# The last layer's state brought to nodes by DMA transposes and a GpSimd add instead of TensorE products

## The diff under test

The DMA transposes now follow the fifth layer too, on the same tiles. POOL adds the two turned parts into a new SBUF tile `h_nodes`, and DVE reads that tile where it read `b_q`. The eight products and their semaphore are gone, and their wait for the turned adjacency moved to the sums. The waits that guard `state_parts` and `node_parts` between groups are replaced, and the step tables are new throughout.

```diff
--- before.py
+++ after.py
@@ -43,32 +43,34 @@
 
 AT_LAYER = dict(
 
-    hidden_r_hi=6, hidden_r_lo=8, agg_of_hi=7, agg_of_lo=8, input_r=15, input_n=19, hidden_n=20, gate_z=27,
-
-    agg_hi=12, sigmoid_r=20, sigmoid_z=30, tanh=29, state_hi=37,
-
-    agg_lo=8, reset=17, add_input=19, z_state=25, mix=26, new_state=27, edges=33,
-
-    state_lo=33,
-
-    flip_hi=22, flip_lo=27,
+    hidden_r_hi=2, hidden_r_lo=12, agg_of_hi=3, agg_of_lo=7, input_r=14, input_n=14, hidden_n=15, gate_z=23,
+
+    agg_hi=15, sigmoid_r=21, sigmoid_z=31, tanh=30, state_hi=38,
+
+    agg_lo=10, reset=15, add_input=15, z_state=26, mix=26, new_state=27, edges=38,
+
+    state_lo=38,
+
+    flip_hi=34, flip_lo=38,
 )
 AT_TAIL = dict(
 
-    back=3, sums=24, gram=29, mean_sq=32, rows=39, chunk0=35, chunk1=44, chunk2=49, chunk3=54,
-    project0=66, project1=74, project2=77, project3=82, turn_adj=63,
-
-    spread1=12, spread0=23, relu1=21, sums_hi=28, copy_rows=38, sigmoid0=44, sigmoid1=47, sigmoid2=56, sigmoid3=60,
-    hi0=52, hi1=60, hi2=71, hi3=73, node_hi0=35,
-
-    x1=0, stats1=1, seen1=1, moments1=4, sums_lo=24, gram_prod=24,
-    mean_sq_read=26, norm0=35, norm1=38, norm2=50, norm3=52, out=83, stats0=9, seen0=12, moments0=13,
-    norm0_in=24, node_lo0=36, add_epsilon=58,
-
-    silu0=36, silu1=36, silu2=49, silu3=65, x1_b2=21, pow1=11, pow_ms=26, pow0=17, lo0=46,
-    lo1=51, lo2=70, lo3=70, state0=62,
-
-    load_adj=13, load_res=55, load_x=49, store=93, flip_first=57,
+    sums=16, gram=25, mean_sq=27, rows=31, chunk0=30, chunk1=38, chunk2=47, chunk3=53,
+    project0=69, project1=74, project2=75, project3=79, turn_adj=60,
+
+    spread1=18, spread0=24, relu1=24, sums_hi=26, copy_rows=39, sigmoid0=45, sigmoid1=48, sigmoid2=57, sigmoid3=65,
+    hi0=50, hi1=60, hi2=67, hi3=81, node_hi0=35,
+
+    x1=3, stats1=6, seen1=9, moments1=10, sums_lo=20, gram_prod=25,
+    mean_sq_read=26, norm0=29, norm1=39, norm2=51, norm3=53, out=81, stats0=11, seen0=12, moments0=13,
+    norm0_in=25, node_lo0=37, add_epsilon=60,
+
+    silu0=39, silu1=41, silu2=55, silu3=70, x1_b2=27, pow1=20, pow_ms=35, pow0=23, lo0=54,
+    lo1=59, lo2=71, lo3=76, state0=56,
+
+    load_adj=43, load_res=28, load_x=55, store=113, flip_first=46,
+
+    join_state=9,
 )
 
 
@@ -178,6 +180,7 @@
         ln_shift = one("ln_shift", [GRAPHS])
         xin, x1 = ln_in
 
+        h_nodes = one("h_nodes", [COLS])
         node0_parts = one("first_node_parts", [2, COLS], F16)
         state0_parts = one("first_state_parts", [2, COLS], F16)
         state0 = one("first_state", [COLS])
@@ -232,7 +235,7 @@
         state0_parts_ready, state0_ready = sem("state0_parts_ready"), sem("state0_ready")
 
         adj_turned, adjT_ready = sem("adj_turned"), sem("adjT_ready")
-        back_done, x1_ready, x1b2_ready = sem("back_done"), sem("x1_ready"), sem("x1b2_ready")
+        joined, x1_ready, x1b2_ready = sem("joined"), sem("x1_ready"), sem("x1b2_ready")
         sums_done, sums_hi, sums_ready, sums_lo = (sem("sums_done"), sem("sums_hi"),
                                                    sem("sums_ready"), sem("sums_lo"))
         gram_done, gprod_ready, ms_done = sem("gram_done"), sem("gprod_ready"), sem("ms_done")
@@ -349,11 +352,13 @@
             flip_first(0)
 
             def layer(s, n, l, q):
-                if at_layer(q, "flip_hi") and l < LAYERS - 1:
-
+                if at_layer(q, "flip_hi"):
+
+                    if l == 0 and n > 0:
+                        sp.wait_ge(joined, order(s, n - 1) + 1)
                     sp.wait_ge(h_hi[s], LAYERS * n + l + 1)
                     flip(s, HI, node_hi[s])
-                if at_layer(q, "flip_lo") and l < LAYERS - 1:
+                if at_layer(q, "flip_lo"):
                     sp.wait_ge(h_lo[s], LAYERS * n + l + 1)
                     flip(s, LO, node_lo[s])
 
@@ -419,12 +424,23 @@
 
             def layer(s, n, l, q):
                 if at_layer(q, "state_lo"):
+                    if l == 0 and not (isinstance(n, int) and n == 0):
+
+                        pool.wait_ge(node_lo[s], 16 * LAYERS * n)
                     pool.wait_ge(h_hi[s], LAYERS * n + l + 1)
                     pool.tensor_tensor(state_parts[s][:, LO, :], state[s][:, :], state_parts[s][:, HI, :],
                                        ALU.subtract).then_inc(h_lo[s], 1)
 
             def tail(s, n, q, nxt):
                 m = order(s, n)
+                if at(q, "join_state"):
+
+                    if not (isinstance(m, int) and m == 0):
+                        pool.wait_ge(x1_ready, m)
+                    pool.wait_ge(node_hi[s], 16 * LAYERS * (n + 1))
+                    pool.wait_ge(node_lo[s], 16 * LAYERS * (n + 1))
+                    pool.tensor_tensor(h_nodes[:, :], node_parts[s][:, HI, :], node_parts[s][:, LO, :], ALU.add)\
+                        .then_inc(joined, 1)
                 if at(q, "x1_b2"):
 
                     pool.wait_ge(xout_ready, m + 1)
@@ -516,7 +532,7 @@
                 if at_layer(q, "state_hi"):
                     if l == 0 and not (isinstance(n, int) and n == 0):
 
-                        act.wait_ge(back_done, order(s, n - 1) + 1)
+                        act.wait_ge(node_hi[s], 16 * LAYERS * n)
                     act.wait_ge(h_ready[s], k)
                     act.activation(state_parts[s][:, HI, :], state[s][:, :], ACT.Copy).then_inc(h_hi[s], 1)
 
@@ -716,11 +732,11 @@
                 m = order(s, n)
                 if at(q, "x1"):
 
-                    dve.wait_ge(back_done, m + 1)
+                    dve.wait_ge(joined, m + 1)
                     dve.wait_ge(xres_loaded, 16 * m + 16)
                     first = order(s, n) * GRAPHS
                     for g in range(GRAPHS):
-                        ins = dve.scalar_tensor_tensor(out=x1[:, g, :], in0=b_q[:, g * P:(g + 1) * P],
+                        ins = dve.scalar_tensor_tensor(out=x1[:, g, :], in0=h_nodes[:, g * P:(g + 1) * P],
                                                        scalar=maskT[:, bass.ds(first + g, 1)], in1=xres[:, g, :],
                                                        op0=ALU.mult, op1=ALU.add)
                     ins.then_inc(x1_ready, 1)
@@ -872,11 +888,11 @@
                     if l == 0:
                         pe.wait_ge(edges_ready[s], n + 1)
                     else:
-                        pe.wait_ge(node_hi[s], 16 * ((LAYERS - 1) * n + l))
+                        pe.wait_ge(node_hi[s], 16 * (LAYERS * n + l))
                     aggregate(b_a[s], nodes, HI, edges[s])
                 if at_layer(q, "agg_of_lo"):
                     if l > 0:
-                        pe.wait_ge(node_lo[s], 16 * ((LAYERS - 1) * n + l))
+                        pe.wait_ge(node_lo[s], 16 * (LAYERS * n + l))
                     aggregate(b_a[s], nodes, LO, edges[s]).then_inc(agg_done[s], 1)
                 if at_layer(q, "input_r"):
                     pe.wait_ge(agg_hi[s], k)
@@ -898,8 +914,7 @@
 
             def tail(s, n, q, nxt):
                 m = order(s, n)
-                if at(q, "back"):
-
+                if at(q, "sums"):
 
                     if nxt is not None:
                         pe.wait_ge(adjT_ready, m + STREAMS)
@@ -907,16 +922,6 @@
 
                         pe.wait_ge(adjT_ready, COUNT)
                         pe.wait_ge(normed_ready, CHUNKS * m)
-                    pe.wait_ge(h_hi[s], LAYERS * n + LAYERS)
-                    pe.wait_ge(h_lo[s], LAYERS * n + LAYERS)
-                    for g in range(GRAPHS):
-                        for part in (HI, LO):
-                            ins = pe.matmul(b_q[:, g * P:(g + 1) * P], state_parts[s][:, part, g * P:(g + 1) * P],
-                                            ident16[:, :], start=(part == HI), stop=(part == LO))
-                    ins.then_inc(back_done, 1)
-                if at(q, "sums"):
-
-
                     pe.wait_ge(adjT_ready, m + 1)
                     for g in range(GRAPHS):
                         pe.wait_ge(norm_ready[1], GRAPHS * m + g + 1)
```

## What the kernel has to compute

```python
def L0(x, adj, mask, weight, w_ih, w_hh, b_ih, b_hh):      # five layers
    A = (adj != 0); h = x
    for l in range(5):
        m = einsum('bnd,de->bne', h, weight[l])
        agg = einsum('bij,bid->bjd', A, m)
        h = gru_cell(agg, h, w_ih, w_hh, b_ih, b_hh)
    return h * mask[..., None]

def L1(x, adjacency, epsilon, W1, b1, rms_weight, W2, b2):
    agg = epsilon * x + einsum('bnm,bmd->bnd', adjacency, x)
    h = silu(rmsnorm(agg @ W1 + b1, rms_weight))
    return h @ W2 + b2

h = relu(layernorm(x)); x = x + L0(h, adj, nodemask, ...)
h = relu(layernorm(x)); x = x + L1(h, adj, ...)
```

## The kernel as it stood

| what | value |
| --- | --- |
| median of 3 runs (1106.1 to 1107.76) | 1107.39 us |
| the profiled execution, and its span | 1104.17 us, 1102.0 us |
| PE, DVE busy over the span | 1036.3 us (94%), 967.8 us (88%) |
| ACT, POOL busy over the span | 770.6 us (70%), 668.7 us (61%) |
| one DMA transpose of one part (128 x 512), x256: issue to landing, median | 2.4 us |
| DMA queues, share of the 16 engines | 31.2% |
| identity products (line 914) | x256, 219 ns each by the records |
| idle of PE before line 914, largest causes | issue 5.4 us, 9 times; POOL `state_parts` 3.9 us, once |

### Its profile

How to read it: one execution, slowest core, us unless ns; L and a number is a source line. 1 busy time by engine, 2 the same in 40 slices (tenths; PEclk the granted TensorE clock), 3 DMA queues, 4 the chain that set the end, 5 groups by cost and what they waited for, 6 DMA issues and landing times.

```text
span 1102.0 us, 21498 instructions
## 1 busy us (share of the span) xinstructions
PE 1036.3 (94%) x7250; PEld 591.1 (54%) x7250; DVE 967.8 (88%) x2106; ACT 770.6 (70%) x1416; POOL 668.7 (61%) x616
## 2 busy tenths in 40 slices
PE   5678999999999999999999999999999999999875
PEld 4234555555555555555555555555555555555443
DVE  5378999999999999999999999999999999998642
ACT  2256777777777777778777777787777777877642
POOL 1123656666666666667676666676666666766554
PEclk8699999999999999999999999999999999999976
DMA  5123344233323332333233323332333233432110
GB/s 126 39 51 67 75 77 87 56 74 74 86 67 81 81 82 57 79 68 86 67 81 81 80 58 75 73 86 67 81 81 78 60 72 75 82 63 54 43 29 20
DMA packets 245238, 77.66 MB, mean 70 GB/s; under 512 B 177232, under 2 KB 244944, under 8 KB 245200
## 3 DMA queue, kind: packets, MB, share of 16 engines
q1 hardware_dynamic: 245200, 77.19, 31.2%
HBM read 26.81 MB, written 8.39 MB: 32 GB/s over the span
## 4 chain that ended last, share of the span: by engine, by line
PE 51%; issue 13%; DVE 13%; POOL 12%; ACT 5%; DMA 3%; SPq 1%; POOLq 0%; DVEq 0%
PE b_g L836 28%; PE b_a L836 5%; PE b_p L965 4%; PE b_q L836 4%; POOL state_parts L423 3%; PE b_a L847 3%; POOL active L445 3%; POOL active_parts L449 2%; DVE ln_out L650 2%; PE b_q L923 2%; DVE b_a L695 2%; POOL rms L439 2%; DVE reset_hn L681 1%; DVE nmix L701 1%; DMA node_parts<-state_parts 1%
## 5 line engine op out<-in xcount | busy, mean ns | idle before, releaser
L836 PE MATMUL b_g<-state_parts,w_state 128*128 128x512 f16 x1152 | 324.7, 381 | 11.2 <-DVE reset_hn L681 7.1
L836 PE MATMUL b_g<-agg_parts,w_agg 128*128 128x512 f16 x960 | 242.7, 382 | 9.4 <-ACT agg_parts L502 7.7
L423 POOL TENSOR_TENSOR state_parts<-state,state_parts 128x512 f16<-128x512 f32 x160 | 185.7, 1160 | 69.1 <-ACT state_parts L521 67.9
L445 POOL TENSOR_TENSOR active<-normed,sigm 128x512 f32<-128x512 f32 x128 | 163.1, 1274 | 90.7 <-ACT sigm L544 90.7
L836 PEld LDWEIGHTS b_g<-state_parts,w_state 128*128 128x128 f16 x1152 | 102.7, 100 | 102.9 <-DVE reset_hn L681 21.7
L521 ACT ACTIVATE state_parts<-state 128x512 f16<-128x512 f32 x160 | 100.7, 629 | 80.8 <-DVE state L707 79.9
L836 PEld LDWEIGHTS b_g<-agg_parts,w_agg 128*128 128x128 f16 x960 | 92.4, 98 | 120.8 <-DVE agg_parts L675 10.9
L449 POOL TENSOR_TENSOR active_parts<-active,active_parts 128x512 f16<-128x512 f32 x128 | 147.3, 1162 | 0.5 <-ACT active_parts L548 0.5
L681 DVE SCALAR_TENSOR_TENSOR reset_hn<-b_g,hn_bias,rgate 128x512 f32<-128x512 f32 x160 | 119.6, 748 | 22.1 <-PE b_g L836 19.7
L514 ACT ACTIVATE ncand<-npre,bih_in 128x512 f32<-128x512 f32 x160 | 115.0, 719 | 26.4 <-DVE npre L688 26.4
L836 PE MATMUL b_a<-agg_parts,w_agg 128*128 128x512 f16 x480 | 131.7, 384 | 0.0
(11 more groups left out here) (115 smaller groups left out, 1735.4 us busy)
## 6 DMA issues: line engine op xcount, KB each, us to landing
xin<-in_x_dram SPq DMA_DIRECT2D x32, 256.0 KB, 3.2
adj_in<-in_adj_dram SPq DMA_DIRECT2D x32, 256.0 KB, 3.2
xres<-in_x_dram SPq DMA_DIRECT2D x32, 256.0 KB, 3.5
out_dram<-xout SPq DMA_DIRECT2D x32, 256.0 KB, 2.5
node_parts<-state_parts SPq DMA_TRANSPOSE x256, 2.4
w_in<-in_L_gnn_W_dram SPq DMA_DIRECT2D x2, 256.0 KB, 4.5
first_state_parts<-first_node_parts SPq DMA_TRANSPOSE x32, 3.8
gru_in<-in_L_gnn_weight_dram SPq DMA_DIRECT2D x1, 320.0 KB, 3.3
```

The costliest lines, as they stand in the source:

```text
L423: pool.tensor_tensor(state_parts[s][:, LO, :], state[s][:, :], state_parts[s][:, HI, :], ALU.subtract).then_inc(h_lo[s], 1)
L445: pool.tensor_tensor(active[c][:, :], normed[c][:, :], sigm[c][:, :], ALU.mult)\
L836: ins = pe.matmul(out[:, :], w[:, wp, g * P:(g + 1) * P], parts[:, ap, :], start=(first and k == 0), stop=(last and k == len(which) - 1))
```

## Forecast, written ahead of the run

The prediction took PE to bound the middle of the kernel, with DVE close behind. From 1107.4 us it took 10 us for the removed products and added 2.4 us at the end, giving 1099 us, range 1088 to 1109.

## On the chip

Change in run time: +6.6%.

The changed kernel takes 1179.72 us (median of 4 runs, 1176.0 to 1184.27) against 1106.74 us before (4 runs). The ratio is 1.0664, 95% interval 1.062 to 1.0708. Spread over 32 groups, the 73 us are 2.28 us per group.

The account below looks back on a forecast made before the run.

Parts of the forecast that it names:

- DVE does the same four operations from SBUF: In each group, DVE's four `x1` operations read SBUF instead of bank b_q; no added time was counted for them.
- PE bounds the middle, with DVE close behind: Over the middle of the kernel, PE is busy 693.08 and DVE 662.09 of 700 us, at the full granted clock.
- The products give back 0.45 us per group: Removing eight products per group frees about 0.45 us of PE, 14 us in 32 groups, of which 10 us come through.
- POOL and the DMA queues can carry the join and the transposes: Added are 64 transposes on queues 31.2% busy and a 1.16 us add per group on POOL, busy 462.77 of 700 us.
- At the end 2.4 us are lost: In the last group, low part's end to `x1` takes 3.6 us instead of 1.2, lost once with nothing to hide it.
- The other side: Rival: the new path reaches `x1` late, DVE stands about 0.6 us per group, about 1116 us; chance of slower 0.14.
- The sums: The forecast's closing arithmetic: 1107.4 - 10 + 2.4, rounded to 1099 us; the rival's total was about 1116 us.

## Looking back

### Why the prediction was wrong

It forecast 1099 us (1088 to 1109), faster, and the kernel takes 1179.72 us, slower by 6.6%. The main cause: `x1`, the four DVE operations of a group that add the input to the last layer's state, now has both tensor inputs in SBUF and is held up by POOL's instructions, which makes some 60 of the 73 us; with `x1` reading PSUM and the rest of the change in place the kernel took 1118.83 us. Point by point:

- **DVE does the same four operations from SBUF: the step that failed.** They were priced as before, at no added cost. Their input moved from PSUM to SBUF while the other one was in SBUF already, and from then on each operation that began while a POOL instruction ran was held until that instruction ended. In a middle group two of the four are held to about 1.25 us and two keep 0.35 us, a mean of 796 ns in place of 344: 1.81 us per group. In all, the operations keep DVE busy for 88.0 us in place of 36.0, 52 us more. Shown in three ways. With that one operand of the kernel before taken from SBUF (the input tile in place of the state), and nothing else changed, it took 1197.83 us against 1104.49. With POOL held until `x1` is done, the changed kernel took 1120.33 us and a group's four operations 1.14 us. With the products put back and `x1` reading PSUM, while the rest of the change and the wait for the join stayed, it took 1118.83 us. The Trainium skill, page "SBUF — State Buffer", section "Who interferes with whom", has the rule: "A DVE instruction with two SBUF inputs contends with a GpSimd instruction that reads SBUF". It adds that a DVE instruction with at most one SBUF input, outside the modes that use two ports, doesn't. The trace agrees in both halves: 344 to 796 ns for `x1`, 748 to 747 ns for `reset_hn` with one input in PSUM, of which no record exceeds 757 ns though 66 of 102 began while POOL ran an instruction.
- **PE bounds the middle, with DVE close behind.** Half right. PE was 99% busy by its records, but DVE stood at 662 of 700 us, and the cost landed there. Once `x1` grew, `agg_parts`, which DVE's order puts behind it, came late, and PE waited 46.9 us in 700. In seven groups between 170 and 950 us the granted clock then fell to 0.50 as well, which made such a group 35.20 us long where its neighbour took 33.57; the prediction had the full clock throughout.
- **The products give back 0.45 us per group, 0.3 to 0.35 of it as time.** The time didn't come. With POOL held, the kernel without products has PE busy for 683.90 us in 700; the kernel with them and the same wait for the join has 691.84. Per group that is 0.36 us of PE, somewhat less than the 0.45, and it appears as idle time, since the one took 1120.33 us and the other 1118.83. The hold on POOL differs too between these two, so what the removal alone is worth stays open. This step failed too: even with `x1` at its old length the kernel without products, at 1120.33 us, lies above the forecast's range.
- **POOL and the DMA queues can carry the join and the transposes.** Right. Added to the old operations with nobody waiting for them, they left the kernel at 1107.66 us, where the new order alone had 1105.59.
- **At the end 2.4 us are lost.** Right in mechanism and nearly in size: from the low part's end to `x1` the chain has 2.7 us more. The four operations behind it then take 2.02 us in place of 1.14.
- **The other side: DVE waits about 0.6 us per group for the longer path, 1116 us.** The mechanism is real and was measured at 0.35 us per group: waiting for the join made 1118.83 us out of 1107.66. It was named as a danger and left out of the sum. With it in, and `x1` at its old duration, the change would already have been no gain. But it is 11 us of 73.
- **The sums.** 1107.4 - 10 + 2.4 is 1099.8, not 1099. And 0.6 us in 32 groups on top of that is 1119, where the prediction has 1116. Neither matters to the outcome.
- **The new step tables** were not priced, and cost nothing that can be measured: 1105.59 us against 1104.49, ratio 1.0011 (0.9998 to 1.0024).

The parts of the 73 us: tables about 1 us, added work about 2 us and the wait for the join 11 us, each as the difference of two kernels. That leaves about 59. `x1` beside POOL accounts for 52 us of it by its own records, and the lower clock, by an estimate of 1.6 us in each of seven groups, for 11. The difference of the two kernels that differ by `x1`'s operand and the products is 61 us. So the account closes to within a few us, with the clock's part estimated.

### What to carry to other kernels

Before moving a DVE operand from PSUM to SBUF, count the operation's tensor inputs in SBUF and look at what POOL does at that time in the timeline: with two of them, an operation that would begin while a POOL instruction runs is to be priced at the rest of that instruction and its own length behind it. Here two of a group's four operations were held in one order and three of four in another, so the place in the order decides the price. Where the move is wanted all the same, put the operation into a gap of POOL, or hold POOL for it; here a hold of 1.55 us per group (one wait) gave back 59 us. An operation that a full engine runs in fixed order is paid for by whatever stands behind it, so look which other stream's step comes next.

### What the runs showed of the hardware

- One POOL instruction of 128 x 512 holds a 128 x 128 DVE operation of 0.34 us with two SBUF inputs for up to its own length: 1287 ns at most in the changed kernel, 1455 ns with `x1` reading one tile twice. All 58 held operations of the changed kernel end 0.14 to 0.15 us after a POOL instruction does. In the other direction the price is small: in the changed kernel the 56 instructions of POOL (lines 431 and 465) that began while an `x1` operation was on record took 1.16 to 1.29 us, 1.21 on average, and the others of the same lines 1.16 on average. The Trainium skill, "SBUF — State Buffer", section "SBUF: two separate sides", calls the pair of ports that DVE and GpSimd share an exclusive lock, and says the second to come blocks for the whole instruction. The trace agrees: a held operation runs at the end of POOL's instruction and not at a lower rate beside it, and POOL's instructions grow by a little in the cases where the operation came first.
- The time depends on when, not only on what. `first_node_parts` on DVE also reads two SBUF tiles, and kept 681 ns before and 682 after in the stretch from 200 to 900 us. In the changed kernel it starts in a gap of POOL:

```profile
524.50 1.16 POOL L431 TENSOR_TENSOR state_parts<-state,state_parts 128x512 f16<-128x512 f32 x1 [0.30 <-ACT state_parts L537]
...
526.84 0.68 DVE L671 SCALAR_TENSOR_TENSOR first_node_parts<-ln_out,first_node_parts 128x512 f16<-128x512 f32 x1
...
527.81 1.27 POOL L461 TENSOR_TENSOR active<-normed,sigm 128x512 f32<-128x512 f32 x1 [2.15 <-ACT sigm L560]
```

  Outside that stretch the kernel before has one case in which it began while POOL ran, and there it took 1141 ns. So the trace of the kernel before already held the effect, in one of 32 records:

```profile
61.29 1.16 POOL L423 TENSOR_TENSOR state_parts<-state,state_parts 128x512 f16<-128x512 f32 x1 [6.66 <-ACT state_parts L521]
...
61.85 1.14 DVE L655 SCALAR_TENSOR_TENSOR first_node_parts<-ln_out,first_node_parts 128x512 f16<-128x512 f32 x1
```

- `edges`, with a single SBUF input and the output in SBUF, grew as well, from 417 to 648 ns, once the new order put it beside POOL's work. That it is the same contention was not isolated by a run; in the kernel with the new tables alone it took 540 ns, and the time didn't move.
